# Second layer of a two-layer convolution kernel: another order of work within a step, and a row-halved output product

## What was changed

In a step, TensorE runs the transform back of block j-4 ahead of the forward transform of block j-2, and ScalarE copies its result right after the pixel copy. The rest of 64 channels is gated so that the first half of the pixels stands on partitions 0 to 63 and the second half on 64 to 127; the weights of the rest are loaded on both halves, and two matmuls of 64 rows replace two of 128. The output product then runs in three pieces in place of six, each of them for both pixel halves. One ScalarE copy goes: the GELU of the rest writes directly to the upper partitions. The tables that place taps, sums, products and normalisation in the steps are new.

```diff
@@ -1060,7 +1060,7 @@
             @block.sync
             def _(sp):
                 loads = [(wi_raw, win.rearrange("(p t) o -> p t o", t=T)), (half_filter, filt), (spread, spread_in),
-                         (wo[:, 0, :], wout[0:P]), (wo[0:REST, 1, :], wout[P:H2]),
+                         (wo[:, 0, :], wout[0:P]), (wo[0:REST, 1, :], wout[P:H2]), (wo[REST:, 1, :], wout[P:H2]),
                          (taps[:], wdw1.rearrange("(t p) k -> p t k", p=P)), (forward[:], forward_in), (inverse[:], inverse_in)]
                 for to, source in loads:
                     sp.dma_start(to, source).then_inc(f_weights, 16)
...
@@ -1365,13 +1364,18 @@
             COEF_LAG, INV_LAG = 2, 4
             CENTRE_AT = {4: (0, 1), 7: (1, 1)}
             POOL_CENTRE_AT = 4
-            PRODUCT_AT = {4: (0, 1, 1), 5: (1, 3, 1), 6: (3, 4, 1), 7: (4, 5, 1), 0: (5, 6, 2), 1: (6, 7, 2), 2: (7, 8, 2)}
-            NORMALISE_AT, HIGH_AT = {0: 0, 2: 1, 3: 2}, {1: 0, 3: 1, 6: 2}
-            GELU_REST_AT, ASIDE_AT, GELU_AT, GATE_AT = 0, 1, 3, 4
-            TAPS_AT = {5: (0, 0, 3, 1), 6: (0, 3, 6, 1), 7: (0, 6, 8, 1), 0: (1, 0, 2, 2), 1: (1, 2, 4, 2), 2: (1, 4, 6, 2),
-                       3: (1, 6, 8, 2)}
-            OUT_AT = {5: (0, 2), 6: (1, 2), 7: (2, 2), 0: (3, 3), 1: (4, 3), 2: (5, 3)}
-            SUM_AT = {6: (0, 2), 7: (1, 2), 0: (2, 3), 1: (3, 3), 2: (4, 3), 3: (5, 3)}
+            PRODUCT_AT = {4: (0, 2, 1), 5: (2, 4, 1), 6: (4, 5, 1), 7: (5, 6, 1), 0: (6, 8, 2)}
+
+            FIRST_ADDED = 6
+            NORMALISE_AT, HIGH_AT = {0: 0, 1: 1, 3: 2}, {1: 0, 2: 1, 4: 2}
+            GELU_REST_AT, GELU_AT, GATE_AT = 0, 3, 4
+
+            TAPS_AT = {4: (0, 0, 0, 1, 1), 5: (0, 1, 1, 2, 1), 6: (0, 2, 4, 8, 1),
+                       0: (1, 0, 2, 3, 2), 1: (1, 3, 3, 4, 2), 2: (1, 4, 7, 7, 2), 3: (1, 7, 7, 8, 2)}
+            OUT_AT = {5: (0, 2), 7: (1, 2), 1: (2, 3)}
+
+            FIRST_SUMS_AT, SUMS_AT, LAST_SUMS_AT = {0: (1, 3)}, {6: (0, 2)}, {2: (2, 3)}
+
 
             x_high, x_low = high, low
 
...
@@ -1381,7 +1385,7 @@
             u = sb("f_u", [P, 2, T, UR, UW])
             y = xs[:, 2:4, 0:2, :]
             product = sb("f_product", [P, PRODUCTS, CW])
-            aside = xs[0:REST, 2, 2, :]
+            aside = xs[REST:2 * REST, 2, 2, :]
             s1_ps = [banks[:, i, 0:CH] for i in (0, 1)]
             coef_ps, inv_ps = banks[:, 2, 0:CH], banks[:, 3, 0:CH]
             acc = banks[:, 4:6, :].rearrange("p a n -> p (a n)")
...
@@ -1542,19 +1546,21 @@
                                                 inverse[:], start=True, stop=True)
                     last.then_inc(inv_ready, 1)
 
-                def project_out(b, c, s, w):
+                def project_out(b, c, s, m):
                     g = b * NC + c
-                    m, h = w // 2, w % 2
                     n = W if tail(c) else HALF
-                    from_ = 0 if tail(c) else h * HALF
-                    if w == 0:
+                    of = slice(m * P, (m + 1) * P)
+                    if m == 0:
                         pe.wait_ge(gated, g + 1)
-                    after(pe, summed, g * OUTS + w - 1)
-                    to = out_ps[w % 2][:, 0:n]
-                    nc.tensor.matmul(to, wo[:, 0, m * P:(m + 1) * P], y[:, s, 0, from_:from_ + n], start=True, stop=False)
-
-                    nc.tensor.matmul(to, wo[:, 1, m * P:(m + 1) * P], y[:, s, 1, from_:from_ + n],
-                                     start=False, stop=True).then_inc(out_ready, 1)
+                    after(pe, summed, g * OUTS + 2 * m)
+                    for h in range(1 if tail(c) else 2):
+                        nc.tensor.matmul(out_ps[h][:, 0:n], wo[:, 0, of], y[:, s, 0, h * HALF:h * HALF + n], start=True, stop=False)
+
+                    for h in range(1 if tail(c) else 2):
+                        own = slice(h * REST, (h + 1) * REST)
+                        last = nc.tensor.matmul(out_ps[h][:, 0:n], wo[own, 1, of], y[own, s, 1, h * HALF:h * HALF + n],
+                                                start=False, stop=True)
+                    last.then_inc(out_ready, 1)
 
                 def slot(b, k, odd):
                     for j in range(NBLK):
...
@@ -1562,14 +1568,14 @@
                             project(b, k, odd, j)
                         if opening(b, k) and j in (1, 3):
                             tensor[j // 2](pe)
+                        if transformed(b, k, j - INV_LAG):
+                            transform_back(b, k, j - INV_LAG)
                         if transformed(b, k, j - COEF_LAG):
                             transform(b, k, j - COEF_LAG)
-                        if transformed(b, k, j - INV_LAG):
-                            transform_back(b, k, j - INV_LAG)
                         if j in OUT_AT:
-                            w, back = OUT_AT[j]
+                            m, back = OUT_AT[j]
                             if chunk_at(b, k, back):
-                                project_out(*chunk_at(b, k, back), place(b, odd, back), w)
+                                project_out(*chunk_at(b, k, back), place(b, odd, back), m)
                 over_slots(pe, slot)
 
             @block.scalar
...
@@ -1626,7 +1632,7 @@
                                 act.wait_ge(x1_stored[place_], B * C // XS * 16)
                         wait_window(b, c)
 
-                        after(act, out_ready, (g - 1) * OUTS)
+                        after(act, out_ready, (g - 1) * T)
                         after(act, freed, g)
                     else:
                         act.wait_ge(tapped, (2 * g + 1) * CHAIN)
...
@@ -1644,14 +1650,14 @@
                     for j in range(NBLK):
                         if transformed(b, k):
                             keep_pixels(b, k, j)
+                        if transformed(b, k, j - INV_LAG):
+                            write_window(b, k, place(b, odd, 0 if j >= INV_LAG else 1), j - INV_LAG)
                         if j in CENTRE_AT:
                             i, back = CENTRE_AT[j]
                             if chunk_at(b, k, back):
                                 centre(*chunk_at(b, k, back), place(b, odd, back), i)
                         if j == POOL_CENTRE_AT and chunk_at(b, k, 1):
                             pool_centre(*chunk_at(b, k, 1), place(b, odd, 1))
-                        if transformed(b, k, j - INV_LAG):
-                            write_window(b, k, place(b, odd, 0 if j >= INV_LAG else 1), j - INV_LAG)
                         if j in PRODUCT_AT:
                             i0, i1, back = PRODUCT_AT[j]
                             if chunk_at(b, k, back):
...
@@ -1662,11 +1668,9 @@
                             g, s, n = two[0] * NC + two[1], place(b, odd, 2), height(two[1]) * W
                             if j == GELU_REST_AT:
                                 act.wait_ge(tapped, (2 * g + 1) * CHAIN)
-                                nc.scalar.activation(y[0:REST, s, 1, 0:n], y[0:REST, s, 1, 0:n], ACT.Gelu
-                                                     ).then_inc(rest_done, 1)
-                            if j == ASIDE_AT:
+
                                 after(act, gated, g)
-                                nc.scalar.copy(aside[:, 0:n], y[REST:2 * REST, s, 1, 0:n]).then_inc(rest_done, 1)
+                                nc.scalar.activation(aside[:, 0:n], y[0:REST, s, 1, 0:n], ACT.Gelu).then_inc(rest_done, 1)
                             if j == GELU_AT:
                                 act.wait_ge(pooled, (g + 1) * CHAIN)
                                 nc.scalar.activation(y[:, s, 0, 0:n], y[:, s, 0, 0:n], ACT.Gelu).then_inc(gelu_done, 1)
...
@@ -1722,14 +1726,15 @@
                 def slot(b, k, odd):
                     one, two = chunk_at(b, k, 1), chunk_at(b, k, 2)
                     new = following(b, k) if transformed(b, k) else None
-                    for i in (5, 6, 7):
+                    for i in range(FIRST_ADDED, CHAIN):
                         if two:
                             add(*two, place(b, odd, 2), i)
-                        if new and i > 5:
-                            split_low(*new, 1 - odd, i - 6)
+                    if new:
+                        for t in (0, 1):
+                            split_low(*new, 1 - odd, t)
                     if chunk_at(b, k, 0):
                         carry(b, k, place(b, odd, 0))
-                    for i in range(5):
+                    for i in range(FIRST_ADDED):
                         if one:
                             add(*one, place(b, odd, 1), i)
                         if new and i == 2:
...
@@ -1765,17 +1770,24 @@
                     dve.wait_ge(tapped, (2 * g + 2) * CHAIN)
                     dve.wait_ge(gelu_done, g + 1)
                     nc.vector.tensor_tensor(y[:, s, 0, 0:n], acc[:, 0:n], y[:, s, 0, 0:n], ALU.mult).then_inc(freed, 1)
-                    dve.wait_ge(rest_done, 2 * g + 2)
+                    dve.wait_ge(rest_done, g + 1)
 
```

(47 more changed lines are left out.)

## What the kernel has to compute

```python
t = jnp.einsum('bchw,oc->bohw', x, w_in)                     # 384 -> 384 channels
tp = t.reshape(b, hid, hb, P, wb, P)                         # blocks of 8 x 8 pixels
tf = jnp.fft.rfft2(tp, axes=(3, 5))
tf = tf * fft_filter[None, :, None, :, None, :]
tp = jnp.fft.irfft2(tf, s=(P, P), axes=(3, 5))
t = tp.reshape(b, hid, h, w)
t = jax.lax.conv_general_dilated(t, w_dw, window_strides=(1, 1), padding='SAME', feature_group_count=hid, dimension_numbers=('NCHW', 'OIHW', 'NCHW'))
x1, x2 = (t[:, :hid // 2], t[:, hid // 2:])
g = jax.nn.gelu(x1, approximate=False) * x2
return jnp.einsum('bchw,oc->bohw', g, w_out)                 # 192 -> 384 channels, added to x
```

## Where the time went without the edit

| what | value |
|---|---|
| time, median of 3 runs | 3853.81 us (3846.89 to 3858.14) |
| the profiled execution: its time, its span | 3856.97 us, 3855.1 us |
| busy over the span: TensorE, VectorE, ScalarE, GpSimd | 89%, 85%, 74%, 75% |
| 2776 to 3028 us, in the second layer: the same | 240.59, 207.43, 193.42, 188.46 of 252 us |
| granted clock of TensorE in that stretch | 1.00 |
| one tap on VectorE, 128x1024 (line 1759), mean | 1228 ns |
| one filter product on VectorE (line 1748), mean | 552 ns |

### Profiler output for the unedited kernel

How to read it: one execution, slowest core, us unless ns; L and a number is a source line. 1 busy time by engine, 2 the same in 40 slices (tenths; PEclk the granted TensorE clock), 3 DMA queues, 4 the chain that set the end, 5 groups by cost and what they waited for, 6 DMA issues and landing times. The chain is left out here.

```text
span 3855.1 us, 61708 instructions
## 1 busy us (share of the span) xinstructions
PE 3439.1 (89%) x20608; PEld 2729.5 (71%) x20608; DVE 3289.7 (85%) x3354; ACT 2851.5 (74%) x3963; POOL 2901.0 (75%) x1289
## 2 busy tenths in 40 slices
PE   0599999999998999999999499998999998999997
PEld 0587777877777777877777378887677665767764
DVE  7689999999999999999999856665788887888888
ACT  0289899999998999998999522226777776777774
POOL 1179898889999998888998655555777776777775
PEclk9999999999999999999999699999999999999998
DMA  9611212122123222212121389993232333233232
GB/s 368 260 65 64 74 66 81 64 74 81 63 86 90 74 70 76 79 65 74 64 73 54 133 294 385 376 385 144 97 147 108 136 146 114 97 135 147 108 121 102
DMA packets 207724, 504.98 MB, mean 131 GB/s; under 512 B 13396, under 2 KB 96356, under 8 KB 207076
## 3 DMA queue, kind: packets, MB, share of 16 engines
q1 hardware_dynamic: 183492, 439.13, 31.2%
q10 hardware_dynamic: 16768, 58.83, 3.8%
q0 software_dynamic: 7200, 3.54, 0.5%
HBM read 310.36 MB, written 155.71 MB: 121 GB/s over the span
## 5 line engine op out<-in xcount | busy, mean ns | idle before, releaser
L904 DVE SCALAR_TENSOR_TENSOR banks<-u,taps,banks 128x1024 f32<-128x1024 f32 x1344 | 1684.1, 1286 | 90.0 <-ACT banks L731 69.9
L855 POOL TENSOR_TENSOR pool_y<-pool_y,product 128x1024 f32<-128x1024 f32 x512 | 1225.9, 2394 | 182.1 <-ACT product L731 125.7
L611 PE MATMUL banks<-x_high,wq_high 128*128 128x512 f32 x1728 | 731.5, 423 | 32.7 <-issue 32.7
L1706 POOL TENSOR_TENSOR p_x<-p_x,f_product 128x1024 f32<-128x1024 f32 (+1 forms) x272 | 616.8, 2268 | 189.4 <-ACT f_product L1618 163.3
L731 ACT ACTIVATE product<-u,taps 128x1024 f32<-128x1024 f32 x640 | 729.4, 1165 | 8.1 <-POOL pool_y L855 8.1
L611 PE MATMUL banks<-x_high,wq_low 128*128 128x512 f32 x1728 | 688.8, 399 | 0.0
L611 PE MATMUL banks<-x_low,wq_high 128*128 128x512 f32 x1728 | 687.7, 398 | 0.0
L1759 DVE SCALAR_TENSOR_TENSOR banks<-f_u,taps,banks 128x1024 f32<-128x1024 f32 (+1 forms) x510 | 626.5, 1228 | 8.9 <-ACT banks L1618 1.2
L720 ACT ACTIVATE u<-banks,bias 128x512 f32<-128x512 f32 x576 | 403.9, 701 | 158.9 <-PE banks L611 158.7
L611 PEld LDWEIGHTS banks<-x_high,wq_high 128*128 128x128 f32 x1728 | 329.6, 191 | 92.0 <-issue 34.6
L611 PEld LDWEIGHTS banks<-x_low,wq_high 128*128 128x128 f32 x1728 | 328.7, 190 | 80.7
(11 more groups left out here) (210 smaller groups left out, 6730.3 us busy)
## 6 DMA issues: line engine op xcount, KB each, us to landing
st_x<-in_x SPq DMA_DIRECT2D x32, 1536.0 KB, 11.4
loaded<-v_scratch SPq DMA_DIRECT2D x32, 1536.0 KB, 15.0
p_x<-in_x SPq DMA_DIRECT2D x32, 1536.0 KB, 16.4
x_scratch<-p_x ACTq DMA_DIRECT2D x32, 1536.0 KB, 13.0
loaded<-x_scratch SPq DMA_DIRECT2D x32, 1536.0 KB, 9.6
p_x<-x_scratch SPq DMA_DIRECT2D x30, 1536.0 KB, 6.8
out<-p_x SPq DMA_DIRECT2D x30, 1536.0 KB, 5.6
a_x<-in_x SPq DMA_DIRECT2D x29, 1536.0 KB, 7.2
```

Source lines behind the costliest of these rows:

```text
L611: last = nc.tensor.matmul(up[h], w[:, k, t * P:(t + 1) * P], xp[:, s, k, h * HALF:(h + 1) * HALF], start=(k == 0 and i == 0), stop=(k == T ...
L855: nc.gpsimd.tensor_tensor(to, to, product[:, ADDED.index((e, i)) % PRODUCTS], ALU.add).then_inc(pooled, 1)
L904: nc.vector.scalar_tensor_tensor(image(to), shifted(t, tap), taps[:, t, tap:tap + 1], image(acc[d % 2]), ALU.mult, ALU.add).then_inc(done, 1)
L1706: nc.gpsimd.tensor_tensor(to, to, product[:, i % PRODUCTS, 0:height(c) * W], ALU.add).then_inc(pooled, 1)
```

## Timing with the edit

The kernel now needs 2.8% less time.

The kernel after takes 3746.18 us (median of 4 runs, 3743.54 to 3748.47) against 3854.26 us for the kernel before beside it; the ratio is 0.9722, with a 95% interval of 0.9705 to 0.9738. It is 108 us faster. The profiled executions have spans of 3855.1 and 3741.7 us, 113.4 us apart; 105.3 us of that lie in the second layer.

A forecast was written before the change was run, and what follows sets the result against it. TensorE was taken to bound the second layer; 1.5 us of waits and 1.1 us of row overlap, some 2.6 us over about 33 slots, make 86 us, so 3765 us was predicted, range 3700 to 3825 us.

The forecast's parts named there:

- What bounds the stage: Second layer: TensorE bounds the kernel, 33.5 us of work in a 36.2 us slot, waiting or restarting some 2.7 us.
- The rest on half the rows: 64-channel output products on TensorE: paired on opposite row halves, half of full overlap less switching saves 1.1 us a slot.
- The waits: TensorE's waits on window copy and filter product, second layer: new orders and tap places give 1.5 us a slot back.
- all three causes: Second layer: transform back run first, window copy ahead of centre products, taps spread around filter products; together 1.5 us a slot.
- The removed copy and the halved VectorE product aren't on the path: Second layer, ScalarE's copy and VectorE's product: neither is on the path; no gain was counted for them.
- The count of slots: Second layer: 2.6 us a slot gained over about 33 slots, 86 us; the ends change little.
- The slower rival: VectorE's four taps after step 6's product delay TensorE 1 us a slot, no row overlap: about 3887 us; slower 0.09.

## Review

### Why the prediction was right, and where a step missed

The time was forecast as 3765 us (3700 to 3825) with 0.85 for faster; it is 3746.18 us. Direction and mechanism held; three terms of the sum were off.

**What bounds the stage: held.** The forecast was that TensorE sets the pace of the second layer: 33.5 us of work in a slot of 36.2 us, 2.7 us of it stops. With the 64-channel rest put back on 128 rows, the slot grew by 1.37 us and the kernel by 37 us, though no other engine got more work (its sums then hold other channels too). That shows it for the kernel after. Near the kernel before it holds too: with the old orders and taps and the halved rows, TensorE's 1.37 us less work made the slot 1.18 us shorter. The main cause of the outcome: a slot is 36.32 us before and 32.65 us after, because TensorE has 1.4 us less to do and stops for 0.55 us in place of 2.8. By ratios to the kernel before, the halved rows (together with the removed copy and the new places of sums, products and normalisation, which no run takes apart) brought 30 us, the two new orders added to them 43 us, and the new places of the taps on top of that 35 us; by the time from the second layer's first projection matmul to the end, in one trace of each, it is 33, 42 and 30 us.

**The rest on half the rows: the mechanism held, the size was too low per slot.** The forecast counted half of an overlap of 0.86 us, less something for switching, 1.1 us a slot. In the trace the four 64-row passes, 641 ns each, finish within 1.13 us, so they overlap nearly fully, two and two. The Trainium skill ("TensorE: Matmul & The Clock Gate", The mechanism) has matmuls on different row groups running side by side; the trace agrees. A piece for both pixel halves is still only 0.47 us shorter, not 0.86: the four full passes ahead of the 64-row ones take 1.81 us instead of 1.72, and from the first of the 64-row passes to the end of the projection step behind them it is 3.77 us instead of 4.32 with all rows, 0.55 less where full overlap would give 0.86. The Trainium skill ("TensorEngine Tiling (Array Packing)", Key Properties) says that a change of the tiling mode drains the engine; the two delays fit that, though no run here tells it from another cost at the change. So it is 1.4 us a slot for 1.1 forecast: more overlap and more loss around it than the forecast had.

**The waits: the largest miss.** The forecast gave back 1.5 of 2.7 us a slot. It was 2.3 us: slot less work is 36.32 - 33.5 = 2.8 us before and 32.65 - 32.1 = 0.55 after. In the step behind the gate the trace of before has two stops in a row: the forward transform waited for a filter product held up by the gate, then the transform back waited for a window copy held up by two centre products, 1.65 us together, with 0.55 us in each of two other steps. The timeline of TensorE in the kernel before, then that of VectorE:

```profile
3026.68 0.89 PE L1534 MATMUL banks<-pixels,forward 128*128 128x384 f32 x2 [0.26 <-DVE spectra L1748]
3028.48 0.91 PE L1541 MATMUL banks<-inverse,spectra 128*128 128x128 f32 x6 [0.91 <-ACT f_u L1609]
```

```profile
3024.85 1.22 DVE L1771 TENSOR_TENSOR p_x<-p_x 64x1024 f32<-64x1024 f32 x1
3025.99 0.54 DVE L1748 TENSOR_TENSOR spectra<-banks,filt_sb 128x384 f32<-128x384 f32 x1
```

Putting the copy behind the centres again brought a wait of 1.62 to 1.68 us back once a slot and cost 44.6 us. Putting the transform back behind the forward transform cost 30 us, since it no longer fills the wait for the product behind the gate: 0.99 us in place of 0.28, and another of 0.28 in step 1. With the old places of the taps two transforms a slot waited, 0.26 us behind the gate and 0.77 us in step 7 for a filter product behind five taps, which cost 30 us. The forecast had all three causes and took two thirds of what they gave. One stop was left, and the forecast did not name it: the gate still stands ahead of a filter product and decides its start.

**"The removed copy and the halved VectorE product aren't on the path": wrong for the product.** The 64-partition product of 1024 columns took 1.22 us and the next instruction started 1.14 us after it; split in two of 512 columns, the second behind a semaphore of the first, it takes 1.45 us to the next start (3012.02 to 3013.47, 0.69 us each). That is 0.3 us more, and it lies just ahead of the one filter product for which TensorE still waits. What it costs was not measured by itself; the wait there is 0.28 us. For the removed copy the trace of before bears the forecast out, though no run takes it alone: ScalarE made that copy at 3014.29 and then sat idle twice, 0.33 and 1.34 us, for TensorE's forward transforms before the GELU that the gate waits for.

**The count of slots: too high.** 33 slots were taken at the full gain. The trace has 26 full slots at 3.67 us, 2.9 us from the filling of the pipeline and 7.1 us from the slots between the two images, 105.3 us in all; the other 8.1 us between the two traces lie ahead of the second layer. From the last full slot to the end both kernels take 84.2 us, so nothing is gained there. 105 to 108 us over 3.67 us are 29 slots. This miss and the too low gain per slot (2.6 for 3.67 us) worked against each other: 2.6 x 33 = 86 us (which gives 3768 us; 3765 was said), 3.67 x 29 = 106 us. That the two errors partly cancelled is luck.

**The slower rival: it fell.** It had VectorE's four taps in a row behind step 6's filter product hold TensorE up by 1 us a slot. They run from 3021.44 to 3026.60 in the kernel after, and the filter product of step 7 right behind them ends at 3027.15. TensorE meanwhile does an output piece from 3023.67 to 3026.53, then a projection and a transform back, and the forward transform that needs this product has no wait, 1.7 us later. The timeline of VectorE, then that of TensorE:

```profile
3021.44 3.93 DVE L1764 SCALAR_TENSOR_TENSOR banks<-f_u,taps,banks 128x1024 f32<-128x1024 f32 x3
3025.41 1.28 DVE L1764 SCALAR_TENSOR_TENSOR p_x<-f_u,taps,banks 128x1024 f32<-128x1024 f32 x1
3026.60 0.55 DVE L1753 TENSOR_TENSOR spectra<-banks,filt_sb 128x384 f32<-128x384 f32 x1
```

```profile
3028.88 0.81 PE L1538 MATMUL banks<-pixels,forward 128*128 128x384 f32 x2
```

**The parts don't add.** Undone one at a time from the kernel after, TensorE's order, ScalarE's order, taps and rows cost 30, 45, 30 and 37 us, 142 us for a gain of 108; by ratios, which take each beside its own before, they cost 35, 48, 35 and 40 us, and the sum is further off. With the two orders alone the kernel before gained 40 us, not 75: TensorE then met the next chunk's low part on GpSimd, a wait of 0.46 us a slot that neither the kernel before nor the kernel after has in these stretches. Without the new orders and taps, the halved rows raised the waits for the filter product from 3.9 to 14.1 us in 252 us.

### What to carry to other kernels

When the bounding engine is one of a ring (TensorE, ScalarE, VectorE and back through single PSUM banks), look at the order within a step first: put what frees a bank ahead of long work that nobody waits for, and the product whose input is surely there ahead of the one that may wait, so that it fills the wait. Read the bounding engine's work from the starts of its instructions and count each stop with its restart; the listed idle time alone (13.0 us in eight slots here, 1.6 us a slot) was well below the 2.7 us a slot that the slot length gave. Multiply a gain per slot by the full slots only, and take the ends and seams of the loop apart.

### What the runs showed of the hardware that was not expected

Two products with 64 rows each, on opposite halves of the partitions and into two PSUM banks, run side by side although each is two passes: four passes of 641 ns within 1.13 us. Around them 0.4 of the 0.86 us was lost at each piece: 0.09 us ahead of them and 0.31 us up to the end of the projection step behind them.

On VectorE, halving the columns of a 64-partition product took it from 1.22 to 0.69 us, not to 0.61; from start to start two halves take 1.45 us, one whole 1.14.
